# Head 1's K and Q projected in the first pass over x, V alone in the second; x reloaded in float32 in every pass

## What was changed

The first pass projects K and Q of head 1 as well as K, Q and V of head 0, which is 32 jobs instead of 20; the second pass projects V of head 1 alone, 8 jobs instead of 20. The passes of heads 2 to 15 keep their jobs. The scratch `xbf`, its stores and the waits on them are gone; every later pass reads the float32 input through the same converting transfer as the first. The weights of head 1 are loaded ahead of x tile 1 instead of after the first pass's last tile.

```diff
-    xbf = nc.dram_tensor("xbf", [8, 4, 128, 2048], BF16)
...
-            for kind in (("K", "Q", "V") if t < 4 else ("K", "V")):
+            work = [("K", hp), ("Q", hp)] if hp != 1 else []
+            if hp == 0:
+                work += [("K", 1), ("Q", 1)]
+            work = [(kind, h) for kind, h in work if kind == "K" or t < 4] + [("V", hp)]
+            for w, (kind, h) in enumerate(work):
                 bank = mm_jobs % 2
                 mm_jobs += 1
                 back = (hp, t - 1) if t else (hp - 1, 7)
...
+                if w == 0:
+                    first_of.add(p)
...
             eng.dma_start(WB[0][:, 2048:6144], wh.ap()[0, :, 2048:6144]).then_inc(sW[0], 16)
+            eng.dma_start(WB[1][:, :], wh.ap()[1, :, :]).then_inc(sW[1], 16)
             eng.dma_start(XB[1][:, :], xch.ap()[1, :, :]).then_inc(sX[1], 16)
             for t in range(2, 8):
                 eng.wait_ge(sPJ, job_no[("V", 0, t - 2)] + 1)
-                eng.wait_ge(sXS[t % 2], 16 * (t // 2))
                 eng.dma_start(XB[t % 2][:, :], xch.ap()[t, :, :]).then_inc(sX[t % 2], 16)
-            eng.dma_start(WB[1][:, :], wh.ap()[1, :, :]).then_inc(sW[1], 16)
             eng.dma_start(wrtb[:, :], WrTd.ap()[:, :]).then_inc(sLdG, 16)
-            for p in range(2):
-                eng.wait_ge(sXS[p], 64)
             for hp in range(1, H):
                 for t in range(8):
                     if hp + 1 < H and t == 2:
                         weights(hp + 1)
                     eng.wait_ge(sPJ, job_no[("V", hp, t - 2) if t >= 2 else ("V", hp - 1, t + 6)] + 1)
-                    eng.dma_start(XB[t % 2].rearrange("p (n f) -> p n f", n=4), x_scratch(t)).then_inc(sX[t % 2], 16)
+                    eng.dma_start(XB[t % 2][:, :], xch.ap()[t, :, :]).then_inc(sX[t % 2], 16)
...
-            for t in range(8):
-                eng.wait_ge(sX[t % 2], x_count(0, t))
-                eng.dma_start(x_scratch(t), XB[t % 2].rearrange("p (n f) -> p n f", n=4)).then_inc(sXS[t % 2], 16)
...
-                    if kind == "K":
-                        eng.wait_ge(sX[t % 2], x_count(hp, t))
+                    if p in first_of:
+                        eng.wait_ge(sX[t % 2], x_count(pass_no[p], t))
```

More of the change, by code:

```diff
@@ L109, in build_nc @@
     sW0, sW = sem("w0"), [sem("wa"), sem("wb")]
-    sX, sXS = [sem("x0"), sem("x1")], [sem("xs0"), sem("xs1")]
+    sX = [sem("x0"), sem("x1")]
     sPJ, sPE = sem("proj"), sem("projev")
@@ L146, in build_nc @@
     mm_jobs = 0
+    pass_no, first_of = [], set()
     for hp in range(H):
         for t in range(8):
-            for kind in (("K", "Q", "V") if t < 4 else ("K", "V")):
+            work = [("K", hp), ("Q", hp)] if hp != 1 else []
[3 more added lines that the diff above has]
+            for w, (kind, h) in enumerate(work):
                 bank = mm_jobs % 2
@@ L154, in build_nc @@
                     q = add_job(("T",) + back, 1 - bank)
-                    p = add_job((kind, hp, t), bank)
+                    p = add_job((kind, h, t), bank)
                     units[hp] += [(p, k) for k in range(8)] + [(q, 0)] + [(p, k) for k in range(8, 16)]
+                    pass_no += [hp, hp]
                 else:
-                    p = add_job((kind, hp, t), bank)
+                    p = add_job((kind, h, t), bank)
                     units[hp] += [(p, k) for k in range(16)]
+                    pass_no += [hp]
+                if w == 0:
+                    first_of.add(p)
+    pass_no += [H]
     units[H] = [(add_job(("T", H - 1, 7), mm_jobs % 2), 0)]
     def pass_of(p):
-        return jobs[p][1] + (jobs[p][0] == "T" and jobs[p][2] == 7)
+        return pass_no[p]
     def turn_units(s):
@@ L198, in evac_count @@
         return (3 * (i // 4) + i % 4, i // 4 + 1)
-    def x_scratch(t):
-        return dap(xbf, t * 128 * 8192, [[2048, 128], [128 * 2048, 4], [1, 2048]])
     def x_count(hp, t):
```

## What the kernel has to compute

```python
# x: (4, 4096, 2048), 16 heads of 128, 8 experts of rank 64
xq, xk, xv = x @ wq.T, x @ wk.T, x @ wv.T            # split into 16 heads
probs = softmax(einsum('bqhd,bkhd->bhqk', xq, xk))
a = einsum('bhqk,bkhd->bqhd', probs, xv) @ wo.T
x = layernorm(x + a)
p = softmax(x @ Wr.T + br)                           # one expert per token
h = einsum('nd,erd->ner', x, A)
y = einsum('ner,eor->neo', h, B) / 64
x = layernorm(x + y[argmax(p)] * max(p))
```

## The kernel as it stood

| | before |
|---|---|
| time, median of 3 | 3182.91 us |
| profiled execution: its time | 3179.07 us |
| profiled execution: its span (core 6, the slowest) | 3177.5 us |
| spans of the 8 cores | 3167.4 to 3177.5 us |
| granted TensorE clock, mean of each core | 0.972 to 0.975 |
| TensorE matmul busy | 2916.5 us, 92% |
| VectorE busy | 2200.2 us, 69% |
| ScalarE busy | 2105.7 us, 66% |
| software DMA queue (x, weights) | 314.62 MB, 33.5% of 16 engines |
| hardware DMA queue (stores, reloads of the output) | 50.37 MB, 4.7% |
| HBM read / written | 385.98 MB / 41.94 MB |

### Profiler output for the unedited kernel

How to read it: one execution, slowest core, us unless ns; L and a number is a source line. 1 busy time by engine, 2 the same in 40 slices (tenths; PEclk the granted TensorE clock), 3 DMA queues, 4 the chain that set the end, 5 groups by cost and what they waited for, 6 DMA issues and landing times.

```text
span 3177.5 us, 61560 instructions; the slowest of 8 cores (3167.4 to 3177.5 us)
## 1 busy us (share of the span) xinstructions
PE 2916.5 (92%) x20032; PEld 1554.8 (49%) x20032; DVE 2200.2 (69%) x4160; ACT 2105.7 (66%) x3858; POOL 118.1 (4%) x172
## 2 busy tenths in 40 slices
PE   4569999999999999999999999999999977988895
PEld 1225555555555555555555555555555533443442
DVE  0048878787878787878787878787878788334434
ACT  0147777777777777777777777777777776444545
POOL 0000000000000000000000000000000000000000
PEclk8789999999999999999999999999999999999997
DMA  9963434343434343434343434343433361722211
GB/s 176 208 179 110 135 112 136 111 135 111 136 111 130 110 130 110 130 110 130 110 130 110 130 110 130 110 130 111 129 111 110 110 113 43 152 58 60 60 47 67
DMA packets 94863, 368.92 MB, mean 116 GB/s; under 512 B 4576, under 2 KB 20960, under 8 KB 88672
## 3 DMA queue, kind: packets, MB, share of 16 engines
q0 software_dynamic: 70272, 314.62, 33.5%
q1 hardware_dynamic: 24288, 50.37, 4.7%
HBM read 385.98 MB, written 41.94 MB: 135 GB/s over the span
## 4 chain that ended last, share of the span: by engine, by line
PE 81%; DMA 6%; DVE 5%; ACT 4%; issue 4%; ACTq 0%; DVEq 0%; POOL 0%; POOLq 0%; SPq 0%
PE psP L329 30%; PE psQ L355 14%; PE psS L341 13%; PE psO L368 13%; PE psD L386 7%; DMA big<-xch 3%; DVE negm L617 3%; DMA xbf<-big 2%; PE psE L458 2%; PE psH L445 1%; PE psP L324 1%; ACT big L510 1%; ACT big L501 1%; DVE big L715 1%; DVE big L641 1%
## 5 line engine op out<-in xcount | busy, mean ns | idle before, releaser
L617 DVE TENSOR_REDUCE negm<-psS 128x1 f32<-128x1024 f32 x1024 | 1251.8, 1222 | 548.1 <-PE psS L341 547.2
L329 PE MATMUL psP<-big 128*128 128x512 bf16 x5120 | 1290.5, 383 | 109.0 <-DMA big<-xch 87.6
L510 ACT ACTIVATE big<-psS,negm 128x1024 bf16<-128x1024 f32 x768 | 857.2, 1116 | 482.6 <-DVE negm L617 481.3
L329 PEld LDWEIGHTS psP<-big 128*128 128x128 bf16 x5120 | 501.3, 99 | 711.3 <-issue 134.8
L341 PE MATMUL psS<-big 128*128 128x512 bf16 x2048 | 610.2, 380 | 0.7 <-ACT big L510 0.6
L368 PE MATMUL psO<-big 128*128 128x512 bf16 x2048 | 599.3, 379 | 0.0
L355 PEld LDWEIGHTS psQ<-identb,big 128*128 128x128 bf16 x6144 | 395.9, 98 | 257.3 <-issue 117.1
L355 PE MATMUL psQ<-identb,big 128*128 128x128 bf16 x6144 | 468.2, 219 | 44.5 <-ACT big L501 35.4
L501 ACT COPY big<-psQ 128x512 f32<-128x512 f32 x768 | 443.1, 577 | 12.3 <-PE psQ L355 12.1
L510 ACT ACTIVATE pb<-psS,negm 128x1024 bf16<-128x1024 f32 x256 | 285.3, 1115 | 183.1 <-DVE negm L617 182.7
L641 DVE TENSOR_SCALAR big<-big,gch 128x1024 bf16<-128x1024 bf16 x768 | 340.4, 486 | 0.0
(11 more groups left out here) (80 smaller groups left out, 1355.2 us busy)
## 6 DMA issues: line engine op xcount, KB each, us to landing
big<-xbf POOLq DMA_DIRECT2D x120, 2048.0 KB, 8.4
big<-wh POOLq DMA_DIRECT2D x15, 1536.0 KB, 17.0
big<-xch POOLq DMA_DIRECT2D x8, 2048.0 KB, 21.3
xbf<-big SPq DMA_DIRECT2D x8, 2048.0 KB, 21.4
adram<-ost SPq DMA_DIRECT2D x64, 128.0 KB, 3.6
big<-woch POOLq DMA_DIRECT2D x4, 2048.0 KB, 39.6
big<-adram SPq DMA_DIRECT2D x4, 2048.0 KB, 13.6
y<-big SPq DMA_DIRECT2D x8, 1024.0 KB, 4.3
```

Of the source, the lines that this page charges most:

```text
L329: mm = eng.matmul(bank, WB[hp % 2][:, m * 2048 + k * 128:m * 2048 + (k + 1) * 128], XB[t % 2][:, k * 512:(k + 1) * 512], start=(k == 0), s ...
L510: eng.activation(PB[R % 4][:, c * 1024:(c + 1) * 1024], psS[:, (s % 2) * 1024:(s % 2 + 1) * 1024], AF.Exp, bias=negm[:, b + c:b + c + 1], ...
L617: eng.reduce_max(negm[:, b + c:b + c + 1], psS[:, (s % 2) * 1024:(s % 2 + 1) * 1024], axis=AX.X, negate=True).then_inc(sM, 1)
```

## A guess before measuring

Limits by stage: DMA in the first pass, the maximum and exponential loop (VectorE) in the changed second, TensorE busy for 153.7 of 155 us in a later pass. Sum: 3183 − 33 − 8 + 3 = 3145 us, range 3128 to 3200.

## Measured

The kernel now needs 1.1% less time.

| | before | after |
|---|---|---|
| time | 3182.8 us (median of 4) | 3148.8 us |
| ratio | | 0.9894, interval 0.987 to 0.9918 |
| profiled execution: its time | 3179.07 us | 3148.12 us |
| profiled execution: its span | 3177.5 us (core 6) | 3146.6 us (core 7) |
| spans of the 8 cores | 3167.4 to 3177.5 us | 3133.2 to 3146.6 us |

All times here are medians over the executions in which no die ran at a lower clock, and beside the four runs of the kernel before only one of the changed kernel's four was such, 3148.8 us. The profile comes from a second session, in which the changed kernel took 3147.23 us (median of 4) against 3178.70 (median of 16), ratio 0.9901 (0.9887 to 0.9916). The change saves 31 to 34 us.

A forecast was written before the change was run, and what follows sets the result against it.

The forecast's parts named there:

- The first pass: First pass: without stores, tiles 0 to 3 TensorE-bound, 4 to 7 load-bound; second pass's first tile near 163 us, 33 us gained.
- The second pass: Second pass: loses 12 jobs, the loop of maximum and exponential sets the pace; 155 us becomes 147, 8 us gained.
- The other passes: Other 14 passes: float32 refills of 14.5 to 15.5 us just fit within 15.6 us of work; 3 us allowed.
- fixed delay: Float32 tile loads: 2 to 3 us on top of at least 11.5 us for 4 MB.
- The way to slower: Later passes: 17 us refills stall TensorE four times a pass by 1.4 us, 78 us over 14, 3220 us; slower 0.17.
- the moved jobs: 12 jobs moved from second to first pass, 3.5 us each at full clock; the second pass loses 41 us of TensorE.

## Review

### Why the prediction was nearly right, and which term it sized wrong

The main cause of the measured gain is that the first pass no longer stores 16 MB of bf16 x. That pass was bound by DMA: the 16 engines were busy for its whole length (share 1.01 to 1.03) while TensorE was busy for 28 to 36 of every 60 us. With the scratch taken out, and K and Q of head 1 left in the second pass (their weights loaded early, as in the change), the kernel took 3134.95 us against 3178.70 us before. The whole change took 3147.23 us in the same set of runs. With 16 MB stored again in such a way that no refill of x waited for a store, the second pass got its first tile at 174.4 us in the mean of the cores, against 146.8 without stores and 191.8 in the kernel before: at least 28 of those 45 us are DMA time of the stores, and the rest may be the waits on them.

The forecast was 3145 us from a start of 3183, 38 us saved; 3148.8 us was measured, 34 us saved, and 31.5 us (3178.70 − 3147.23) in a second set of runs of both kernels. On the slowest core the terms measured are 31 us in the first pass, 2 in the second and 1 lost after them.

- **The first pass, 33 us gained.** The forecast had float32 tiles taking 12 to 13 us of transfer once the stores were gone, tiles 0 to 3 bound by TensorE at 17.5 us and tiles 4 to 7 by loads at about 15, and the second pass starting near 163 us. Measured: TensorE busy for 60.00 of 60 us in the first half, 15 us per tile after it (two tiles from 121.46 to 151.30), and the second pass's first matmul at 165.0 us instead of 195.56, or 31 us. Right in mechanism and within 2 us in size.
- **The second pass, 155 us down to 147, 8 us gained.** This is the term that was mis-sized. Its start was wrong: the old second pass took 152.1 us, not 155, as it has less to do beside the projections (982 matmuls in 151 us, against 1104 in 155 us of a later pass). Its end left out the loads: on the slowest core the pass now takes 150.5 us (164.98 to 315.52), because TensorE waits 2.92 us and 5.47 us for tiles 1 and 2. Their refills share the DMA engines with the 3 MB of head 2's weights, and a pass with V alone asks for them sooner. With these weights loaded two tiles later the two waits shrank from 8.4 us to 1.0 and the kernel took 3141.97 us in one execution. The forecast set the pace by VectorE, 145 us and 2 more for V. With the bf16 scratch kept, where the refills are light, the pass took 143.1 us, so that pace was 4 us too slow, and about this much the omitted waits put back: on the median core the changed kernel's pass takes 147 us. That the length came out right there is luck. About 2 us were gained on the slowest core instead of 8, and 4.5 us in the mean of the cores.
- **The other passes, 3 us lost to float32 refills at 14.5 to 15.5 us within 15.6 us of work.** Measured: a median of 14.5 us to landing (13.4 to 17.2 over the later passes), 1.1 us of TensorE waiting for 110 of them, and 157.70 us per pass against 157.60. With only the reload turned to float32, and stores and waits kept, the kernel lost 6.4 us, 5 of them by the late first tile of the second pass. The forecast added 2 to 3 us of fixed delay to the transfer of a tile; no row shows that part by itself, and what is shown is the whole, 14.5 us.
- **The way to slower, refills of 17 us stalling TensorE four times a pass to 3220 us.** It did not happen; the longest of the 110 refills took 17.2 us, and most left room.
- **What the sum hid.** The forecast counted the moved jobs as a gain. Alone they are one, of 5 us (3173.38 us). Beside the removal of the scratch they are a loss of 12 us: once the stores are gone, 12 more jobs make TensorE the limit for tiles 0 to 3 (busy for 60.00 of 60 us, where it is busy for 43.10 without them) while DMA stands at 0.71. The second pass then starts 14.5 us later than without them (165.0 against 150.47), of which it gives back about 1 us.

For a float32 refill the Trainium skill, page "DMA: Bandwidth & Descriptors", section "Anatomy of one DMA — SWDGE (gpsimd) path", gives a fixed 2.0 us plus the bytes at 436 GB/s; for the 4 MB read that would be an estimate of 11.6 us. The measured median is 14.5 us with all 8 cores loading, and for the 2 MB bf16 tile 8.4 us against 6.8, so the measurement decides.

### What to carry to other kernels

Ask of each stage which resource is full, and value each part of a change against that resource alone: the same move of 12 jobs was worth 5 us while DMA was the limit, and cost 12 us once another part of the change had relieved DMA. A cached bf16 copy pays only if the reload is what waits; here it saved 6 us per refill that nobody waited for, and its stores, with the waits on them, cost 44 us in the one stage where DMA was full. When a pass gets less work, its refills come due sooner, so look at what shares the queue with them.

### What the runs showed of the hardware

After a wait of some microseconds TensorE ran at half rate for a while. After the waits of 2.92 and 5.47 us in the changed kernel's second pass, a pair of score matmuls took 1.06 us instead of 0.59. Stretches of that kernel, the first two right behind the waits and the third between them. Columns are busy us (count) of TensorE matmuls, its weight loads, VectorE, ScalarE and GpSimd, then granted clock, DMA share and GB/s:

```profile
182.00:186.00 4.00, 3.84 (x10) 1.36 (x11) 1.45 (x2) 0.32 (x3) 0.00 (x0) 0.50 1.05 160
204.90:208.00 3.10, 3.08 (x14) 1.73 (x15) 0.00 (x0) 0.59 (x1) 0.00 (x0) 0.51 0.90 164
188.00:200.00 12.00, 7.52 (x64) 3.96 (x62) 10.52 (x20) 8.34 (x16) 0.53 (x1) 1.00 1.02 171
```

The granted clock of 0.50 and 0.51 is the lower of the two levels, 1.2 GHz, and 1.00 is the upper, 2.4 GHz. The Trainium skill, page "TensorE: Matmul & The Clock Gate", section "HAM oscillation — how this bites in real kernels", describes waits for DMA that send TensorE back to the low rate; the trace agrees, with 1.06 us beside 0.59. A wait for DMA is not the only way to it. With head 2's weights loaded two tiles later the granted clock was 0.56 over 176 to 179 us, though no wait of TensorE since 164 us was longer than 1.5 us; it had been busy for 2.50 of the 5 us from 168 to 173. From 183 us on the clock stood at 1.00 in that run, so the second fall did come with the wait.

Where stores were issued faster than they drained (the run with stores that no refill waited for, where a store's larger piece landed 46.6 us after its issue in the median), the issue itself took time. SyncE's timeline of that run:

```profile
69.18 0.53 SPq L280 DMA_DIRECT2D xbf<-big  x1
...
105.55 23.17 SPq L280 DMA_DIRECT2D xbf<-big  x1
...
161.23 24.71 SPq L280 DMA_DIRECT2D xbf<-big  x1
```

An issue that took 0.53 us early in the pass took 23 to 25 us later, so an engine that only issues can stall without a wait of its own.
